# Expert stages without a loop, and reordered routing stages

## The edit

The loop of the expert stages is written out for all 39 tiles on TensorE, VectorE and ScalarE. In the first routing stage the input is loaded through two queues (SyncE's and ScalarE's), the first chunk's statistics are made in two halves, and statistics and inverse roots of later chunks stand at other places of VectorE's order. In the last routing stage the reciprocals and two routing steps on VectorE, and the order around the spread on TensorE, are exchanged. In both, the expert numbers are made before the wait for the table, ScalarE halves the second layer's bias in place of VectorE, and TensorE's run-up no longer waits for the indices.

```diff
@@ -325,6 +325,10 @@
                             p.at[:], None, ALU.is_equal).then_inc(p.s_slot, 1)
     nc.vector.tensor_tensor(p.before[:], p.start[:, 1:E + 1].unsqueeze(1).to_broadcast([P, ET, E]),
                             g.const[:, C_TILE:C_TILE + ET].unsqueeze(2).to_broadcast([P, ET, E]), ALU.is_le)
+    dve.drain()
+    nc.vector.tensor_reduce(p.eidf[:], p.before[:], AX.X, ALU.add)
+    dve.drain()
+    nc.vector.tensor_scalar(g.eid[:], p.eidf[0:1, :], float(E - 1), None, ALU.min)
     dve.wait_ge(p.s_ids, 1)
     nc.vector.tensor_scalar(p.above[:], ids, 0.0, -1.0, ALU.is_gt, ALU.mult)
     nc.vector.tensor_scalar(p.none[:], ids, 0.0, g.const[:, C_DUMP:C_DUMP + 1], ALU.is_equal, ALU.mult)
@@ -333,26 +337,27 @@
                                    op0=ALU.add, op1=ALU.add)
     dve.drain()
     nc.vector.tensor_tensor(g.idx[:], p.above[:], p.none[:], ALU.add).then_inc(g.s_idx, 1)
-    nc.vector.tensor_reduce(p.eidf[:], p.before[:], AX.X, ALU.add)
     dve.drain()
-    nc.vector.tensor_scalar(g.eid[:], p.eidf[0:1, :], float(E - 1), None, ALU.min)
-    dve.drain()
 
 
 def ready_first_tile(nc, dve, g):
 
 
     dve.wait_ge(g.s_w, 16 * (2 * E + 1))
-    nc.vector.tensor_scalar(g.b2, g.b2, 0.5, None, ALU.mult)
-    dve.drain()
     e = dve.value_load(g.eid[0:1, 0:1], min_val=0, max_val=E - 1)
     nc.vector.tensor_copy(g.w1s[:, 0, :], g.w1[:, bass.ds(e * W1, W1)])
 
 
+def halve_bias(nc, act, g):
+
+
+    act.wait_ge(g.s_w, 16 * (2 * E + 1))
+    nc.scalar.mul(g.b2, g.b2, 0.5)
+
+
 def run_up(nc, pe, g, r):
 
 
-    pe.wait_ge(g.s_idx, 1)
     for _ in range(RUNUP):
         nc.tensor.matmul(r.table, g.const[:, C_ONE:C_ONE + P], g.const[:, 0:OFFS], start=True, stop=True)
 
@@ -381,35 +386,30 @@
             sem(n) for n in ("var", "std", "rs", "xn", "xa", "tp", "xT", "used"))
         s_upto, s_rank, s_small, s_marks = (sem(n) for n in ("upto", "rank", "small", "marks"))
         xn, xt = g.xn, g.xt
-        s_src = [sem(f"src{n}") for n in range(5)]
+        s_src = {n: sem(f"src{n}") for n in (0, 1, 2, 4, 6)}
         router = Router(nc, m, "first", g, psL, psI[:, 0:OFFS])
         plan = Plan(m, "first", m.ps("psC_first", [P, HALF]))
         warm = sb("warm", [1, 1])
         ids = psT[0][:, 0:ET]
         block = ctx.enter_context(nc.Block(no_gpsimd_drain=True))
 
-        def cols(n):
-            return slice(n * HALF, (n + 1) * HALF)
-
         def live(c):
             return 0 <= c < CHUNKS
 
-        def source(n):
-
-            return n if n < 2 else 1 + n // 2
+        def load_x(eng, n, count):
+            eng.dma_start(xt[:, 4 * n:4 * (n + count), :],
+                          d.x[:, n * HALF:(n + count) * HALF].rearrange("p (j d) -> p j d", d=D))\
+                .then_inc(s_src[n], 16)
 
         @block.sync
         def _(sp):
-            for n in range(groups):
-                sp.dma_start(xt[:, 4 * n:4 * n + 4, :], d.x[:, cols(n)].rearrange("p (j d) -> p j d", d=D))\
-                    .then_inc(s_src[source(n)], 16)
-                if n == 1:
-                    sp.dma_start(g.const[:, 0:C_DIAG], d.const[:, 0:C_DIAG]).then_inc(s_small, 16)
-                    sp.dma_start(g.wr[:], d.router_w).then_inc(s_small, 16)
-                    sp.dma_start(g.br[:], d.router_b.partition_broadcast(P)).then_inc(s_small, 16)
-                if n == 3:
-                    sp.dma_start(g.marks[:], d.marks).then_inc(s_marks, 16)
-                    store_empty(sp, d, g)
+            load_x(sp, 0, 1)
+            load_x(sp, 1, 1)
+            sp.dma_start(g.const[:, 0:C_DIAG], d.const[:, 0:C_DIAG]).then_inc(s_small, 16)
+            load_x(sp, 2, 2)
+            load_x(sp, 6, 2)
+            sp.dma_start(g.marks[:], d.marks).then_inc(s_marks, 16)
+            store_empty(sp, d, g)
             for n in range(groups):
                 load_first_layer(sp, d, g, n)
                 load_second_layer(sp, d, g, n)
...
@@ -454,14 +451,32 @@
                                                    ALU.subtract, ALU.mult)
                 last.then_inc(s_xn, 1)
 
-            for t in range(-3, CHUNKS + 1):
-                fresh, ready, choose, place = live(t + 3), live(t + 2), live(t), live(t - 1)
-                if ready and t < 0:
-                    inverse(t + 2)
-                if t == -2:
-                    normalise_first()
-                if t == 0:
-                    dve.wait_ge(s_small, 3 * 16)
+            dve.wait_ge(s_src[0], 16)
+            statistics(0, 0, 4)
+            dve.drain()
+            aggregate(0, 0, 4)
+            dve.drain()
+            variance(0, 0, 4)
+            dve.wait_ge(s_src[1], 16)
+            statistics(0, 4, 8)
+            inverse(0, 1, 0, 4)
+            aggregate(0, 4, 8)
+            dve.drain()
+            variance(0, 4, 8)
+            normalise_first()
+            inverse(0, 2, 4, 8)
+            for c in (1, 2):
+                dve.wait_ge(s_src[2 * c], 16)
+                statistics(c)
+                dve.drain()
+                aggregate(c)
+                dve.drain()
+                variance(c)
+                if c == 1:
+                    inverse(1, 3)
+            dve.wait_ge(s_small, 3 * 16)
+            for t in range(0, CHUNKS + 1):
+                choose, place = live(t), live(t - 1)
                 if choose:
                     dve.wait_ge(s_used, 2 * t + 2)
                     router.logits(t)
@@ -473,20 +488,23 @@
                     router.best(t)
                 if place:
                     router.rank(t - 1)
+                if t == 0:
+                    inverse(2, 4)
                 dve.drain()
                 if choose:
                     router.equal(t)
                 if place:
                     router.near(t - 1)
-                if fresh:
-                    statistics(t + 3)
+                if t == 0:
+                    dve.wait_ge(s_src[6], 16)
+                    statistics(3)
                 dve.drain()
                 if choose:
                     router.number(t)
                 if place:
                     router.split(t - 1)
-                if fresh:
-                    aggregate(t + 3)
+                if t == 0:
+                    aggregate(3)
                 dve.drain()
                 if choose:
                     router.pick(t)
...
@@ -506,8 +524,8 @@
                 dve.drain()
                 if choose:
                     router.scan(t).then_inc(s_upto, 1)
-                if ready and t >= 0:
-                    inverse(t + 2)
+                if t == 1:
+                    inverse(3, 5)
                 if place:
                     if t >= 3:
                         dve.wait_ge(router.s_in, t - 2)
@@ -564,6 +582,10 @@
 
         @block.scalar
         def _(act):
+            act.dma_start(g.wr[:], d.router_w).then_inc(s_small, 16)
+            act.dma_start(g.br[:], d.router_b.partition_broadcast(P)).then_inc(s_small, 16)
+            load_x(act, 4, 2)
+
             def normalise(n):
                 s = n // 2
                 for j in range(4):
...
@@ -845,17 +869,10 @@
         s_st = [m.sem(f"s_st{tag}{s}") for s in range(2)]
         block = ctx.enter_context(nc.Block(no_gpsimd_drain=True))
         T = ET
-        LOOPS = (T - 7) // XBUF
-        AFTER = XBUF + XBUF * LOOPS
 
         def steps(eng, step):
 
-            for i in range(1 - XBUF, XBUF):
-                step(i, i, i, 0)
-            with eng.Fori(0, LOOPS) as q:
-                for r in range(XBUF, 2 * XBUF):
-                    step(q * XBUF + r, r, None, q)
-            for i in range(AFTER, T + 1):
+            for i in range(1 - XBUF, T + 1):
                 step(i, i, i, 0)
 
         def live(at, lag):
@@ -1381,15 +1398,15 @@
             turn(3)
             use(3)
             rank(0)
+            turn(4)
+            rank(1)
+            turn(5)
+            use(4)
+            use(5)
             spread(6)
             spread(7)
-            rank(1)
-            turn(4)
-            turn(5)
             project(6)
             project(7)
-            use(4)
-            use(5)
             pe.wait_ge(s_ev, N // 2)
             enter_chunk(nc, pe, router, 0)
             turn(6)
@@ -1576,14 +1593,14 @@
             prepare_early(1)
             route(choose=0, fresh=2)
             inverse(2)
+            route(choose=1, place=0)
             reciprocals(B - 1)
-            route(choose=1, place=0)
+            route(choose=2)
             divide_last(6)
             divide_last(7)
             route(place=1, fresh=3)
             inverse(3)
             normalise(6)
-            route(choose=2)
             route(place=2)
             route(choose=3)
             route(place=3)
@@ -1660,6 +1677,7 @@
             normalise(7)
             for n in (6, 7):
                 turned(n)
+            halve_bias(nc, act, g)
             copy_table(nc, act, router)
             nc.scalar.activation(warm[:], g.const[0:1, 0:1], ACT.Sigmoid)
 
```

(36 more changed lines are left out.)

## What the kernel has to compute

```python
def ffn(x):                                   # top-1 of 8 experts
    top1 = argmax(softmax(x @ router_w + router_b))
    for i in range(8):
        a, g = split(x @ w1[i] + b1[i])       # 128 -> 2 x 512
        y = (a * sigmoid(g)) @ w2[i] + b2[i]  # 512 -> 128
        out += where(top1 == i, y, 0)
x = x + 0.5 * ffn(layernorm(x))
x = x + attention(layernorm(x))               # 16 heads of 8, with a distance bias
x = x + 0.5 * ffn(layernorm(x))
```

## The kernel as it stood

| | |
|---|---|
| time, median of 3 | 1072.04 us (1069.67 to 1072.07) |
| the profiled execution's own time, its span | 1071.04 us, 1069.3 us |
| TensorE busy | 982.2 us (92%) |
| VectorE busy | 903.3 us (84%) |
| ScalarE busy | 731.2 us (68%) |
| GpSimd busy | 361.3 us (34%) |
| GpSimd, gathers of experts a | 39, mean 1029 ns, idle before them 60.8 us |
| GpSimd, scatters of experts a | 39, mean 1139 ns, idle before them 27.0 us |

### Profiler output for the unedited kernel

The page is one execution under the profiler, slowest core; times in us unless marked ns, Lnnn a source line. Parts: engine busy times, 40 slices in busy tenths (PEclk is TensorE's granted clock), DMA queues, the critical chain, the costliest instruction groups (busy, mean ns, idle before and its releaser), DMA issues. The chain is left out here.

```text
span 1069.3 us, 35264 instructions
## 1 busy us (share of the span) xinstructions
PE 982.2 (92%) x11722; PEld 548.8 (51%) x11723; DVE 903.3 (84%) x1634; ACT 731.2 (68%) x1584; POOL 361.3 (34%) x495
## 2 busy tenths in 40 slices
PE   5899995969999999999999999999999987789997
PEld 5699994513333333333333333333333344679997
DVE  6677775779999999999999999999999986767776
ACT  5244442848888888888888888888888865134443
POOL 0167772202222222322222222222223241047775
PEclk9899997969999999999999999999999998679999
DMA  9532224762222222222222222222222434812221
GB/s 312 209 96 65 65 64 114 229 204 65 69 75 66 68 73 62 73 73 62 70 72 62 71 72 60 73 69 62 74 71 63 125 85 146 330 40 65 65 63 39
DMA packets 77774, 102.11 MB, mean 96 GB/s; under 512 B 15499, under 2 KB 54801, under 8 KB 77696
## 3 DMA queue, kind: packets, MB, share of 16 engines
q1 hardware_dynamic: 69056, 84.75, 25.5%
q0 software_dynamic: 6240, 14.44, 4.6%
q10 hardware_dynamic: 2432, 2.36, 0.7%
HBM read 70.62 MB, written 31.78 MB: 96 GB/s over the span
## 5 line engine op out<-in xcount | busy, mean ns | idle before, releaser
L1435 DVE TENSOR_REDUCE nmax<-psS 128x1 f32<-128x1024 f32 x507 | 595.1, 1217 | 37.3 <-PE psS L1268 33.8
L1606 ACT ACTIVATE big<-psE 128x512 f32<-128x512 f32 x1024 | 552.3, 598 | 96.7 <-PE psE L1253 94.0
L1253 PE MATMUL psE<-qop,kop 122*32 122x512 bf16 x4096 | 317.7, 384 | 5.3 <-ACT big L1606 3.7
L1694 POOL TENSOR_TENSOR big<-big,const 128x512 f32<-128x512 f32 x128 | 139.9, 1093 | 464.7 <-ACT big L1606 464.7
L1288 PE MATMUL psV<-big,vst 128*9 128x256 f32 x4096 | 265.9, 379 | 1.5
L1268 PE MATMUL psS<-maxop 32*128 32x512 bf16 x1014 | 172.4, 390 | 22.4 <-DVE nmax L1435 13.7
L1288 PEld LDWEIGHTS psV<-big,vst 128*9 128x9 f32 x4096 | 101.5, 90 | 115.6 <-issue 13.4
L1253 PEld LDWEIGHTS psE<-qop,kop 122*32 122x32 bf16 x4096 | 91.1, 95 | 131.1 <-ACT big L1606 52.9
L1268 PEld LDWEIGHTS psS<-maxop 32*128 32x128 bf16 x1014 | 47.7, 91 | 178.9 <-issue 108.8
L988 ACT ACTIVATE sigb<-psGb,big 128x128 f32<-128x128 f32 x156 | 44.6, 369 | 62.8 <-PE psGb L913 62.8
L988 ACT ACTIVATE siga<-psGa,w1sa 128x128 f32<-128x128 f32 x156 | 44.6, 368 | 62.1 <-PE psGa L913 62.1
(11 more groups left out here) (215 smaller groups left out, 941.4 us busy)
## 6 DMA issues: line engine op xcount, KB each, us to landing
maxop<-qk_parts SPq DMA_DIRECT2D x256, 64.0 KB, 1.8
qop<-qk_parts SPq DMA_DIRECT2D x64, 144.0 KB
kop<-qk_parts SPq DMA_DIRECT2D x64, 144.0 KB
weighted_sums<-osum SPq DMA_DIRECT2D x64, 128.0 KB
qk_parts<-big SPq DMA_DIRECT2D x12, 384.0 KB, 3.2
w1a<-in_w SPq DMA_DIRECT2D x8, 516.0 KB, 8.2
big<-in_w SPq DMA_DIRECT2D x8, 516.0 KB, 5.9
stored_a<-rows SPq DMA_DIRECT2D x8, 512.0 KB, 9.1
```

The costliest lines, as they stand in the source:

```text
L1253: last = nc.tensor.matmul(psE[BANK[turn]][32 * c:32 * c + 32, :], kop[b][0:TROWS, lo:lo + 32], qop[b][0:TROWS, half * HALF:(half + 1) * HALF],
L1435: nc.vector.tensor_reduce(nmax[r % 2][:, qt:qt + 1], psS[n % 2][:], AX.XY, ALU.max, negate=True).then_inc(s_max, 1)
L1606: nc.scalar.activation(prob[r % 2][:, lo:lo + HALF], psE[BANK[16 * (r % NBUF) + n]][:], ACT.Exp).then_inc(s_exp, 1)
L1694: nc.gpsimd.tensor_tensor(dst, dst, diag[:, 4 * h:4 * h + 4, :], ALU.mult).then_inc(s_diag, 1)
```

## A guess before measuring

The prediction took TensorE to bound the expert stages and GpSimd to bound the gain there: 1072.0 - 10 (loop) - 2.5 (first routing stage) - 1 (run-up) - 0.5 (last routing stage) = 1058 us, range 1053 to 1064.

## Measured

The edit saved 0.88% of the run time.

The changed kernel takes 1061.42 us (median of 4 runs, 1060.94 to 1061.66) against 1072.05 us (1069.67 to 1072.48): a ratio of 0.9912, 95% interval 0.9899 to 0.9925. That is 10.6 us less. The profiled execution took 1060.94 us, its span is 1059.1 us.

A forecast was written before the change was run, and what follows sets the result against it.

The forecast's parts named there:

- All four terms of the sum: Gains: 10 us expert loop removed, 2.5 us first routing stage, 1 us TensorE run-up, 0.5 us last routing stage.
- the largest one: Expert stages: removing the loop saves 5.4 us per stage, 10.8 us for both, counted as 10 us.
- The two expert stages are bound by TensorE: Expert stages: TensorE sets the pace, 2.79 us per tile outside the loop, 11.80 us for four inside.
- GpSimd bounds this gain: Expert stages: GpSimd's transfers and issue idle leave it little below 2.8 us per tile, so 10 us counted, not 10.8.
- 2.5 us from ScalarE's idle in the first routing stage: First routing stage: scaling the third group's statistics earlier removes ScalarE's 3.44 us idle, about 2.5 us gained at the last logits.
- 0.5 us per stage from starting TensorE's run-up: Before each expert stage: starting the run-up without the indices gives perhaps 0.5 us, 1 us in all.
- 0.5 us gained in the last routing stage: Last routing stage: a routing step moved into VectorE's 3.42 us wait for the denominators gains 0.5 us.
- likewise: Last routing stage: the spread on TensorE is delayed like the reciprocal, by about 1.5 us.
- the 4 us that the forecast gave them: Both routing stages and the run-up: gains of 2.5, 1 and 0.5 us predicted beside the loop's.
- The strongest way to the other side: Expert stages: fetch gaps make 64 former loop tiles take 3.08 us, not 2.95; 8.3 us more, 1080 us; slower 0.05.

## Looking back

### Why the prediction was right in time and wrong in its reason

The time, 1061.42 us, lies in the range of 1053 to 1064 us that was forecast, 3.4 us above the likeliest value of 1058. All four terms of the sum were off, the largest one the least in proportion, and the reason given for that one was wrong.

**The main cause of the measured 10.6 us is VectorE's loop in the two expert stages, some 7.5 us of it when timed alone.** With the loop written out on VectorE alone the kernel took 1062.58 us against 1070.07 before, a ratio of 0.9932 (0.9914 to 0.9949). With it written out on all three engines and nothing else changed it took 1063.88 against 1071.32, 0.9929 (0.9913 to 0.9946). With it written out on TensorE alone it took 1070.25, 0.9996 (0.9986 to 1.0006). The chain is this: at each jump back to the next round of four tiles about 0.26 us passed on VectorE's sequencer behind the branch (0.04 us where the loop ends), and the read of the next tile's expert number came too late to be hidden, so that VectorE sat idle for 0.34 us (about 0.45 in stage b). From its work on a second layer's result to the end of the copy of the next tile's weights it needed 2.77 us in place of 2.24, with 0.18 us to spare; the copy then ended 0.07 us before TensorE's weight load, and TensorE started late, once in four tiles. TensorE's and ScalarE's own loops cost little: with VectorE's loop gone, a round lost 0.14 us in place of 0.56. With TensorE's loop gone alone a round took 11.75 us as before (11.74), as VectorE's edge then held up the one tile for longer (3.3 us in place of 3.2).

**"The two expert stages are bound by TensorE", and so the loop's loss was TensorE's.** This step failed. Between the edges TensorE does set the pace, busy nearly without a gap, with VectorE waiting 0.56 us for it in each tile. But VectorE's chain from a tile's second layer to the next weights ends only 0.18 us before TensorE needs them, and at the edges it was VectorE that slipped. The figure came out near in spite of it, and that is luck: what a round loses against four tiles outside the loop is the same number whichever engine loses it. Written out, the tiles stand 2.79 us apart, as the forecast took from those outside the loop.

**The size of that term: 10 us counted, 8.3 us found in the traces** (3.56 in the first stage, 4.74 in the second), and 7.4 us timed alone. The forecast took 0.64 us from one round and added 0.29 us for entering the loop. Over the stage the loop cost 104.94 - 36 x 2.79 = 4.5 us, or 0.56 us for each of 8 edges, and the entry is one of these eight: it was counted twice. In the one trace of the changed kernel the first tiles of stage a gave back 0.6 us more, since the first transposes came earlier and then waited for their gathered rows (from tile 0 to tile 2 5.70 us, before 5.09).

**"GpSimd bounds this gain", and so 10.8 us were cut to 10.** Not so: written out, the tiles run at the 2.79 us of those outside the loop. GpSimd's idle time on issue ahead of the scatters fell from 15.9 to 11.5 us, so a part of what had looked like its own pace went with the loop.

**2.5 us from ScalarE's idle in the first routing stage.** Little or none came. The idle of 3.44 us went, as forecast, and the third chunk was normalised at 18.89 us in place of 21.57. But the fourth chunk's scale still stood behind the second routing step on VectorE, so it was normalised at 26.61 us, before 26.44: the lead was given back at the next wait. The input also came later through the two queues: the statistics of the second block began at 6.03 us (before 5.01), those of the second chunk at 10.65 (before 9.79). The indices were ready at 47.27 to 48.54 us in the four traces with the old code of this stage and at 46.98 to 47.94 us in the four with the new, so no more than some tenths of a gain shows.

**0.5 us per stage from starting TensorE's run-up, the matmuls ahead of the first tile, without the indices.** Too small: from the indices to the first transpose the two stages took 4.17 and 3.98 us, before 5.35 and 5.30, so 2.5 us in both. The run-up was the last thing that the first tile waited for; in the changed kernel it waits for its gathered rows. With the run-up's wait for the indices put back into the changed kernel the stretch took 5.48 and 5.15 us. The times agree (1063.77 us with the wait, 1061.42 without) but their intervals overlap.

**0.5 us gained in the last routing stage.** It lost. The reciprocal came 9.95 us after the last attention store in place of 8.11, 1.8 us later, near the forecast of 1.5. But the forecast let the spread of the reciprocals on TensorE follow "likewise", and it came 13.09 us after the store, before 9.11, because the new order on TensorE also puts the logits matmuls in front of it. They took 3.42 us there at a granted clock of 0.50; in the kernel before they came later, at 1.00, and took 1.85. Most was won back at the projections (16.80 against 16.14 us after the store). From the last store to the last logits the three traces with the new order took 34.91 to 35.00 us, the five with the old one 32.22 to 34.18. The spread among the old order's traces goes with the clock: two had a mean granted clock of 0.74 and 0.75 in this stretch and took 32.22 and 32.23 us, three had 0.67 to 0.68 and took 33.59 to 34.18, and the new order's three had 0.66 to 0.68. So at about the same clock the new order costs 0.7 to 1.4 us in the traces. Whether the order has a part in the clock, and how much of the loss reaches the time, is open, since the kernel with the old order back took 1060.79 us, which is not apart from 1061.42.

Together the parts other than the loop were worth 0.4 us by the medians when the loop was put back (1069.71 against 1070.07 us, ratio 0.9994, 0.9985 to 1.0004), and not the 4 us that the forecast gave them. The run-up's gain and the last stage's loss partly cancel; the parts that the change also moves (the expert numbers, the halving of the bias) were not timed by themselves. The loop alone and the rest alone add up to 7.8 us, the whole change to 10.6; the intervals allow for the difference, and what of it is real stays open. The 0.7 us that the lead lost between the first expert stage and the last attention stores lie within the scatter of that stretch: from the last transpose of stage a to these stores the eight traces took 733.8 to 735.3 us, the kernel before 734.0.

The strongest way to the other side, gaps from fetching the longer program, hardly came. The instruction queues moved 0.86 MB in place of 0.57, and the changed kernel has one odd tile in each stage (3.15 and 3.18 us in place of 2.79). In both the copy on VectorE ended just ahead of the weight load (at 117.27 and 996.49 us, with the loads at 117.35 and 996.56): in stage a it began 0.36 us late and took 0.82 us, in stage b it took 0.91, at other tiles 0.70. That a fetch held it is not shown.

The Trainium skill, page "Runtime: NRT & Kernel Launch", section "Instruction fetch mechanics", says that a taken branch whose target lies outside the two pages at hand breaks the sequential prefetch of instructions, and that this is one reason why kernels prefer to be unrolled. The traces agree in that VectorE idled at the jumps back (0.34 us and more in the kernel before) and not where it left the loop; that the 0.26 us behind a jump are a fetch, no run here shows. The Trainium skill, page "Advanced Engine Details and Errata", section "Control Flow Timing", gives about 51 ns for a plain branch and about 108 ns for compare-and-branch. The compare-and-branch rows here took 50 to 74 ns on VectorE, and the 0.26 us behind a jump back come on top, so an edge measured more than the page's figures, and the measurement decides.

### What to carry to other kernels

Where an engine is busy nearly without gaps, a second engine in the same cycle can still be the one that loses time: compare the end of each of its results with the start of the instruction that needs it, and take the smallest difference as its slack. Here a loop edge cost most where it fell on the engine with less slack (0.18 us) than the edge was long (0.53 us), so write out that engine's loop first and try one engine at a time. A wait that is removed in a pipeline of chunks is worth what the last chunk gains, not what the idle row shows: here 3.44 us of idle went and the last chunk gained nothing.

### What was not expected of the hardware

The same run-up can leave TensorE at either clock. These lines are two-microsecond windows in the first tiles of stage a (busy times of TensorE, its weight loads, VectorE, ScalarE and GpSimd; then the granted clock, 1.00 being 2.4 GHz and 0.50 1.2 GHz; the share of the DMA engines and GB/s), of the changed kernel

```profile
54.00:56.00 2.00, 1.19 (x9) 0.85 (x9) 1.39 (x5) 1.08 (x5) 0.85 (x1) 1.00 0.91 303
```

and of the one with the old order in the last routing stage:

```profile
54.00:56.00 2.00, 2.00 (x11) 2.00 (x11) 0.43 (x2) 1.14 (x4) 0.95 (x1) 0.50 1.00 357
```

The two run the same program up to here, with TensorE idle for 1.8 us (changed kernel) and 1.5 us between the end of the run-up and the first transpose. At the lower clock the first three tiles took 6.69 us from first to third transpose, at the higher one 5.70, so single traces of these kernels differ by a microsecond there for no reason in the code before it.
